# Masks of a maximum pass moved from matmuls into the reduction, score masks grouped, stack loads spread over steps

**Profiler page.** How to read it: one execution, slowest core, us unless ns; L and a number is a source line. 1 busy time by engine, 2 the same in 40 slices (tenths; PEclk the granted TensorE clock), 3 DMA queues, 4 the chain that set the end, 5 groups by cost and what they waited for, 6 DMA issues and landing times.

```text
span 984.9 us, 16295 instructions
## 1 busy us (share of the span) xinstructions
PE 857.3 (87%) x5081; PEld 556.1 (56%) x5081; DVE 663.0 (67%) x1306; ACT 476.1 (48%) x781; POOL 542.2 (55%) x609
## 2 busy tenths in 40 slices
PE   4799489999999959989949898989999999999992
PEld 3577344454444434545424453545567888888882
DVE  7668299888878837888738794947533655566544
ACT  3445200555565535555525665665654534266650
POOL 7967360277757665867818678766212413334432
PEclk9899777999999979999979999999998998999997
DMA  6255998225254964332974322103259921233327
GB/s 216 97 201 197 211 151 98 68 58 132 83 152 103 130 168 113 91 98 80 158 143 119 95 70 71 65 18 109 103 200 238 244 59 44 74 89 103 101 64 256
DMA packets 97594, 119.97 MB, mean 122 GB/s; under 512 B 15399, under 2 KB 78954, under 8 KB 96362
## 3 DMA queue, kind: packets, MB, share of 16 engines
q1 hardware_dynamic: 94110, 110.58, 44.8%
q0 software_dynamic: 3408, 8.43, 2.5%
HBM read 57.92 MB, written 61.97 MB: 122 GB/s over the span
## 4 chain that ended last, share of the span: by engine, by line
PE 42%; issue 26%; POOL 20%; DVE 5%; DMA 4%; ACT 2%; SPq 1%; POOLq 0%; ACTq 0%; DVEq 0%
POOL qkp L911 7%; PE mx L1719 5%; PE st L1813 4%; PE o L1827 4%; POOL avp L948 3%; POOL avp L930 2%; DVE mxp L1360 2%; PE pg L1907 2%; POOL mraw L969 1%; PE pu L1896 1%; PE pg L1908 1%; PE pg L1909 1%; PE pg L1659 1%; PE pg L1661 1%; PE pg L1660 1%
## 5 line engine op out<-in xcount | busy, mean ns | idle before, releaser
L1360 DVE TENSOR_REDUCE mxp<-mx 128x1 f32<-128x512 f32 (+3 forms) x576 | 351.6, 654 | 128.7 <-PE mx L1719 94.7
L1149 ACT ACTIVATE pt<-st 128x1024 f32<-128x1024 f32 (+3 forms) x320 | 275.2, 893 | 175.5 <-PE st L1813 94.4
L1813 PE MATMUL st<-qs,ks 128*128 128x512 f32 (+3 forms) x640 | 210.6, 407 | 52.0 <-ACT pt L1149 37.5
L1719 PE MATMUL mx<-ks,qs 128*128 128x512 f32 (+3 forms) x640 | 249.4, 439 | 4.9 <-DVE mxp L1360 2.7
L1719 PEld LDWEIGHTS mx<-ks,qs 128*128 128x128 f32 x640 | 125.2, 203 | 132.3 <-DVE mxp L1360 104.4
L1813 PEld LDWEIGHTS st<-qs,ks 128*128 128x128 f32 x640 | 119.0, 198 | 83.9 <-ACT pt L1149 51.9
L1827 PE MATMUL o<-pt,v 128*17 128x512 f32 (+3 forms) x1280 | 150.3, 542 | 0.0
L911 POOL TENSOR_TENSOR qkp<-ain 128x256 f32<-128x256 f32 (+1 forms) x64 | 97.3, 1552 | 45.6 <-DMA ain<-sa 45.5
L930 POOL TENSOR_TENSOR avp<-aexp,ain 128x256 f32<-128x256 f32 (+1 forms) x64 | 79.9, 1280 | 73.2 <-ACT aexp L1186 73.2
L948 POOL TENSOR_TENSOR avp<-avp 128x128 f32<-128x128 f32 (+2 forms) x144 | 92.8, 676 | 0.0
L1036 POOL DMA_INDIRECT yrows<-xin,rows x39 | 38.3, 981 | 72.0 <-ACT xin L1238 72.0
(11 more groups left out here) (257 smaller groups left out, 1615.2 us busy)
## 6 DMA issues: line engine op xcount, KB each, us to landing
hrows<-pad SPq DMA_DIRECT2D x17, 1032.0 KB, 9.0
mraw<-wmoe SPq DMA_DIRECT2D x17, 384.0 KB, 3.9
wsp<-mhi SPq DMA_DIRECT2D x17, 384.0 KB, 6.3
wsp<-mraw SPq DMA_DIRECT2D x17, 384.0 KB, 6.3
sa<-asb SPq DMA_DIRECT2D x16, 384.0 KB, 3.1
ain<-sa SPq DMA_DIRECT2D x16, 384.0 KB, 3.3
rows<-hrows SPq DMA_DIRECT2D x39, 129.0 KB, 2.2
qs<-sq SPq DMA_DIRECT2D x18, 256.0 KB
```

The source lines that it names most:

```text
L1149: act.activation(pt[:, s % 2, pr, :, off:CH], st[pr][:, :, off:CH], ACT.Exp).then_inc(exped, 1)
L1360: dve.tensor_reduce(mxp[:, u % 2, r, pairs[0]:pairs[-1] + 1, e, k0 // CH], mx[BANK_AT["piece", i] % 3][:, 0:w * len(pairs)].rearrange("p ( ...
L1719: last = pe.matmul(bank[:, n * w:(n + 1) * w], qs[g % 2][:, pair, e, q0:q0 + P], ks[g % 2][:, pair, k0:k0 + w], start=True, stop=not diagonal)
L1813: last = pe.matmul(st[pr][:, e, off:CH], ks[g % 2][:, pr, kb * P:(kb + 1) * P], qs[g % 2][:, pr, e, c * CH + off:(c + 1) * CH], start=True ...
```

**Starting point.**

| what | value |
|---|---|
| median of 3 runs | 984.35 us (982.09 to 991.09) |
| the profiled execution's own time | 986.73 us |
| span of its trace | 984.9 us |
| mean granted TensorE clock | 0.943 |
| busy PE / DVE / ACT / POOL | 857.3 / 663.0 / 476.1 / 542.2 us |
| same, 350 to 450 us, of 100 us | 88.11 / 75.09 / 54.54 / 73.00 us |
| mask matmuls of the maximum pass, L1722 | 256, 60.2 us busy, 240 ns each |
| mask matmuls of the scores, L1816 | 256, 58.5 us busy, 235 ns each |
| weight loads of the maximum pass, L1719, waiting for the reduction at L1360 | 104.4 us |
| reductions at L1360 waiting for matmuls at L1719 | 94.7 us |

**Computes.**

```python
xn = _layernorm(x, axis=-1)
x = x + _L0_attn_ref(xn, ...) + _L0_ffn_ref(xn, ...)
...
# in _L0_ffn_ref, the part that the change acts on
q, k = _rope(q, k)
scores = jnp.einsum('bqhd,bkhd->bhqk', q, k) * HEAD_DIM ** (-0.5)
causal = jnp.tril(jnp.ones((S, S), bool))
scores = jnp.where(causal[None, None], scores, jnp.finfo(scores.dtype).min)
attn = jax.nn.softmax(scores, axis=-1)
ctx = jnp.einsum('bhqk,bkhd->bqhd', attn, v).reshape(B, S, N_HEADS * HEAD_DIM)
x = x + ctx @ wo
```

**Patch.** In the pieces that cross the diagonal, the maximum is now taken by a VectorE operation that adds a mask (`mmaxw`, float32, zeros and then the triangle) and takes the maximum of the sum, writing the sum back to its bank, once for each pair of a piece; the mask matmul of those pieces is gone. The mask matmuls of the scores follow the score matmuls of both heads. The 13 transfers of a later group's stacks are issued one in each step in place of all at once. The negated rows go from `nmr` straight into the stack by four transfers, in place of one store to DRAM and two loads from there.

```diff
@@ -138,6 +138,7 @@
 MAX_STEP = [-1 if AHEAD >= e else next(s for s in range(NS) if GIVEN[s][-1] >= e) for e in PIECE_END]
 
 
+STACK_PARTS = 12
 ORDER = [EXP_SL + i for i in range(NSH)] + list(range(EXP_SL))
 
 
@@ -246,7 +247,6 @@
         nmt = sb("nmt", [P, 2, CH // P, 8], F32R, s2)
         nmr = sb("nmr", [8, 2, CH], F32, s2)
         cmask = sb("cmask", [P, 2 * P + H * H], F32, s2)
-        mmaxb = sb("mmaxb", [P, P], BF16, s2)
         mstb = sb("mstb", [P, P], BF16, s2)
         zb = sb("zb", [P, CH], BF16, s2)
         pad = sb("pad", [P, ROW], F32, s2)
@@ -270,6 +270,7 @@
         osb = sb("osb", [P, CH], F32, s12)
         orec = sb("orec", [P, CH // P, G], F32, s12)
         ctxs = sb("ctxs", [P, 2, CH // P, G * HD], F32, s12)
+        mmaxw = sb("mmaxw", [P, CH], F32, s12)
         s12.close()
 
         s1 = ExitStack()
@@ -358,7 +359,7 @@
         dnh = sb("dnh", [HALF_I, 2 * NEXP, D], F32R, s3)
         dnl = sb("dnl", [HALF_I, 2 * NEXP, D], F32R, s3)
 
-        sb("spare", [P, 64], F32, s3)
+        sb("spare", [P, 16], F32, s3)
         for i in range(NSH - 2):
             mh[i] = sb(f"mh{i}", [P, 6, P], F32R, s3)[:, :, :]
             ml[i] = sb(f"ml{i}", [P, 6, P], F32R, s3)[:, :, :]
@@ -450,7 +451,6 @@
         nt_ready = sem("nt_ready")
         bn = sem("bn")
         nr_ready = sem("nr_ready")
-        nr_out = [sem(f"nr_out{i}") for i in range(2)]
         nr_in = [sem(f"nr_in{i}") for i in range(4)]
         st_ready = sem("st_ready")
         exped = sem("exped")
@@ -657,19 +657,26 @@
                 sp.wait_ge(xn_done, t + 1)
                 sp.dma_start(sx[:, bass.ds(t, 1), :], xn[:, bass.ds(t, 1), :]).then_inc(sx_out, 16)
 
+            def stack_part(g, n, cols, landed):
+
+                if n == STACK_PARTS:
+                    sp.wait_ge(sz_out, 16)
+
+                    sp.dma_start(qs[g % 2][2 * KROWS:2 * KROWS + 2, :, :, :].bitcast(F32), sz).then_inc(landed, 16)
+                    return
+                b, e = n // 2 % 3, n % 2
+                rows = slice(KROWS * e + HD * b, KROWS * e + HD * b + HD)
+                if n < STACK_PARTS // 2:
+                    piece, base, into = (0, 0, 1)[b], 0, qs[g % 2][rows, :, e, cols]
+                else:
+                    piece, base, into = (0, 1, 0)[b], D, ks[g % 2][rows, :, cols]
+                src = sq[piece][base + 64 * g:base + 64 * g + 64, cols].rearrange("(s e d) n -> e d s n", s=2, e=2)
+                sp.dma_start(into.bitcast(F32), src[e]).then_inc(landed, 16)
+
             def load_stack(g, cols, landed):
 
-                for dst, base, order in ((qs, 0, (0, 0, 1)), (ks, D, (0, 1, 0))):
-                    for b, piece in enumerate(order):
-                        src = sq[piece][base + 64 * g:base + 64 * g + 64, cols].rearrange("(s e d) n -> e d s n", s=2, e=2)
-                        for e in range(2):
-                            rows = slice(KROWS * e + HD * b, KROWS * e + HD * b + HD)
-                            into = qs[g % 2][rows, :, e, cols] if dst is qs else ks[g % 2][rows, :, cols]
-                            sp.dma_start(into.bitcast(F32), src[e]).then_inc(landed, 16)
-                if g >= 2:
-                    sp.wait_ge(sz_out, 16)
-
-                    sp.dma_start(qs[g % 2][2 * KROWS:2 * KROWS + 2, :, :, :].bitcast(F32), sz).then_inc(landed, 16)
+                for n in range(STACK_PARTS):
+                    stack_part(g, n, cols, landed)
 
             def early():
 
@@ -734,20 +741,22 @@
                     if kind == "neg":
 
                         sp.wait_ge(nr_ready, u + 1)
-                        sp.dma_start(sn[u], nmr[:, u % 2, :]).then_inc(nr_out[u % 2], 16)
-                        sp.wait_ge(nr_out[u % 2], 16 * (u // 2 + 1))
                         for e in range(2):
-                            sp.dma_start(qs[g % 2][2 * KROWS:2 * KROWS + 2, :, e, c * CH:(c + 1) * CH].bitcast(F32),
-                                         sn[u, 4 * e:4 * e + 4, :].rearrange("(a b) n -> a b n", a=2)).then_inc(nr_in[u % 4], 16)
+                            for n in range(2):
+                                rows2 = nmr[4 * e + 2 * n:4 * e + 2 * n + 2, u % 2, :]
+                                sp.dma_start(qs[g % 2][2 * KROWS:2 * KROWS + 2, n, e, c * CH:(c + 1) * CH].bitcast(F32), rows2).then_inc(nr_in[u % 4], 16)
                 for u in range(NU):
                     if s == UNIT_LAST[u] + 3:
                         g, c = UNITS[u]
                         sp.wait_ge(ctx_ready, u + 1)
                         sp.dma_start(sc[:, 4 * c:4 * c + 4, 64 * g:64 * g + 64], ctxs[:, u % 2, :, :]).then_inc(ctx_out[u % 2], 16)
-                        if u % NCH == NCH - 1 and g + 2 < NG:
-
-                            sp.wait_ge(av_done, UNIT_LAST[u] + 1)
-                            load_stack(g + 2, slice(0, T), stk_in[g % 2])
+                for g in range(2, NG):
+                    at = s - (UNIT_LAST[(g - 1) * NCH - 1] + 3)
+                    if at == 0:
+
+                        sp.wait_ge(av_done, UNIT_LAST[(g - 1) * NCH - 1] + 1)
+                    if 0 <= at <= STACK_PARTS:
+                        stack_part(g, at, slice(0, T), stk_in[g % 2])
                 if s == EARLY_AT - 3:
 
                     sp.wait_ge(av_done, STACKS_FREE)
@@ -792,7 +801,7 @@
             for i in range(2):
                 sp.wait_ge(ctx_out[i], 16 * NU // 2)
             for i in range(4):
-                sp.wait_ge(nr_in[i], 32 * NU // 4)
+                sp.wait_ge(nr_in[i], 64 * NU // 4)
             sp.wait_ge(hb_fill, 16 * (HROWS // (8 * P)))
             sp.wait_ge(sd_read, side_use["proj_b", 1] + 1)
             load_chunk(2)
@@ -1151,7 +1160,7 @@
             def neg_rows(u):
                 act.wait_ge(nt_ready, u + 1)
                 if u >= 2:
-                    act.wait_ge(nr_out[u % 2], 16 * (u // 2))
+                    act.wait_ge(nr_in[(u - 2) % 4], 64 * ((u - 2) // 4 + 1))
                 act.activation(nmr[:, u % 2, :], mx[BANK_AT["neg", u] % 3][0:8, :], ACT.Copy).then_inc(nr_ready, 1)
 
             for s in range(-1, NS + 3):
@@ -1325,7 +1334,8 @@
                     dve.wait_ge(c_in, 16 * 3)
                     dve.wait_ge(id_in, 16)
                     dve.tensor_copy(identb[:, :], ident)
-                    dve.tensor_copy(mmaxb[:, :], cmask[:, 0:P])
+                    dve.memset(mmaxw[:, 0:CH - P], 0.0)
+                    dve.tensor_copy(mmaxw[:, CH - P:CH], cmask[:, 0:P])
                     dve.tensor_copy(mstb[:, :], cmask[:, P:2 * P]).then_inc(cst_bf, 1)
 
                 dve.wait_ge(biased, t + 1)
@@ -1352,14 +1362,21 @@
 
 
             def take_max(i):
-                u, r, pairs, e, k0, w, _ = PIECES[i]
+                u, r, pairs, e, k0, w, diagonal = PIECES[i]
+                bank = mx[BANK_AT["piece", i] % 3]
                 dve.wait_ge(mx_ready, i + 1)
                 if u >= 2:
 
                     dve.wait_ge(nm_step, 2 * (u - 2) + 1)
-                dve.tensor_reduce(mxp[:, u % 2, r, pairs[0]:pairs[-1] + 1, e, k0 // CH],
-                                  mx[BANK_AT["piece", i] % 3][:, 0:w * len(pairs)].rearrange("p (s k) -> p s k", k=w),
-                                  AX.X, ALU.max).then_inc(mx_read, 1)
+                if diagonal:
+
+                    for n, pair in enumerate(pairs):
+                        last = dve.tensor_tensor_reduce(bank[:, n * w:(n + 1) * w], bank[:, n * w:(n + 1) * w], mmaxw[:, CH - w:CH], 1.0, 3.0 * NEG,
+                                                        ALU.add, ALU.max, mxp[:, u % 2, r, pair:pair + 1, e, k0 // CH])
+                    last.then_inc(mx_read, 1)
+                else:
+                    dve.tensor_reduce(mxp[:, u % 2, r, pairs[0]:pairs[-1] + 1, e, k0 // CH],
+                                      bank[:, 0:w * len(pairs)].rearrange("p (s k) -> p s k", k=w), AX.X, ALU.max).then_inc(mx_read, 1)
 
             def negate(u):
                 c = UNITS[u][1]
@@ -1371,7 +1388,7 @@
                 if u >= 2:
                     dve.wait_ge(nt_ready, u - 1)
 
-                dst = nmt[:, u % 2, :, :].rearrange("p r (e a s) -> p r e a s", e=2, a=2)
+                dst = nmt[:, u % 2, :, :].rearrange("p r (e s a) -> p r e a s", e=2, a=2)
                 src = nmx[:, :, :, :].rearrange("p r s e -> p r e s")
                 dve.tensor_copy(dst[:, :, :, 0, :], src).then_inc(nm_step, 1)
                 dve.wait_ge(nm_step, 2 * u + 2)
@@ -1717,10 +1734,7 @@
                 q0 = c * CH + r * P
                 for n, pair in enumerate(pairs):
                     last = pe.matmul(bank[:, n * w:(n + 1) * w], qs[g % 2][:, pair, e, q0:q0 + P],
-                                     ks[g % 2][:, pair, k0:k0 + w], start=True, stop=not diagonal)
-                    if diagonal:
-                        last = pe.matmul(bank[:, (n + 1) * w - P:(n + 1) * w], identb[:, :], mmaxb[:, :],
-                                         start=False, stop=True)
```

(25 more changed lines are left out.)

**After the run.** The edit saved 3.5% of the run time.

| | before | after |
|---|---|---|
| median of 4 runs | 984.65 us (982.09 to 991.09) | 950.24 us (948.11 to 953.71) |
| ratio, 95% interval | | 0.9651 (0.9601 to 0.97) |
| profiled execution, its span | 986.73, 984.9 us | 948.11, 946.3 us |
| mean granted clock | 0.943 | 0.942 |

A forecast was written before the change was run, and what follows sets the result against it. In the attention steps neither the matrix nor the vector engine alone was the bound; each counted in part. Masks near even, transfers about 12 us: 984 minus 12 gives 972 us, 8 times in 10 between 957 and 990.

The forecast's parts named there:

- nothing net from the masks: Attention steps: 13 us of added VectorE work on the path against 12 us of matrix-engine relief, so the masks come out near even.
- the one wait that was counted: Scores starting at 509.45 us, after 12.90 us idle, needed a negated row set stored at 480.02 behind 12 stack transfers.
- the transfers' term: Stack loads: spread loads and a direct transfer take away nearly all of one 12.90 us wait, about 12 us.
- VectorE's price: Maximum pass: fused operations replace plain reductions, 33 us more vector-engine work, 0.4 of it, 13 us, on the path.
- TensorE's relief: Maximum pass: 256 mask matmuls removed at 0.04 to 0.1 us each, 10 to 25 us issue time; 12 us counted.
- Grouping the score masks: Score steps: issuing both heads' score masks together may give 2 or 3 us more.
- The rival that VectorE would put nearly all its 33 us on the path: At group starts VectorE already paces and the removed masks were hidden: 996 us; slower by over 1% had chance 0.14.

**Why the prediction missed: one stall in two was counted.**

The forecast was 972 us (957 to 990): 12 us from the transfers and nothing net from the masks. Measured were 950.24 us. The direction was right, and so was the mechanism of the one wait that was counted; three sizes were not.

**Main cause of the outcome.** A bulk load of 13 transfers stood in the one queue ahead of small, urgent ones. With the transfers' part alone the kernel took 961.65 us against 984.34, 22.7 of the 34.4 us. Spreading the load one transfer in each step gave most or all of that by itself (18.4 us by the medians, 968.0 against 986.44; by the ratios, 0.9783 and 0.9789, all); sending the negated rows directly with the load still in bulk gave about 14 us. The two add up to 32 us and give 22.7 together, since both shorten the same two waits. The Trainium skill, "DMA: Bandwidth & Descriptors", section "Queues, rings and completion order", says that an engine takes the descriptors of a ring in their order. The traces agree: the store of 16 KB was waited for 26 us behind the load and under 2 us with the load spread, for the same rows.

**The step that failed: the size of the transfers' term.** The forecast said that spreading takes away one wait of 12.90 us, "the other row transfers are early enough". That term measured 22.7 us. There were two stalls of one cause. Only one carried the name of the rows' transfer. In the other SyncE stood 26 us on the store of the rows and asked late for expert weights, ScalarE waited 14.51 us for these, and TensorE's wait of 12.00 us was put down to ScalarE's exponential. The waits of TensorE before had it in sight, in the row above the one used:

```profile
PE st L1813 <- ACT pt L1149: 37.5, 32, 12.0
PE st L1813 <- DMA qs<-sn: 13.9, 2, 12.9
```

A single longest wait of 12.0 us where the other 31 average 0.8 us ((37.5 − 12.0) / 31) is no wait for an exponential of 1 us. Followed one engine on, it leads to the same queue. Sending the rows directly did not free that one: the weights went out only 2.4 us earlier, since SyncE then waited 13.2 us for a store of earlier weights behind the same load. It was the bulk load that had to be broken up. Without the two stalls the two units took 27.9 us less in the kernel with the transfers' part alone. About 10.6 us of it came back in the next unit, where the maximum pass waited 3.85 us for the last part of the spread stack and then ran at the lower clock. How much of the 10.6 us is that wait, the clock, or maximum work that the stall had covered before is open. In the changed kernel the loss in that unit is 3.8 us.

**VectorE's price was set too high.** The forecast had 33 us more work and 13 of them on the path. With the masks of the maximum pass alone moved, the lengths of the maximum operations added up to 49.4 us more, but VectorE's busy time rose by 12.8 us (663.0 to 675.8). Single lengths came out as expected or longer: 716 ns for 512 columns, 143 ns for the readout where 82 had been assumed. But the recorded lengths overlap. Timeline after:

```profile
372.10 0.43 DVE L1374 CUSTOM_DVE_ANT_0 mx<-mx,mmaxw 128x256 f32<-128x256 f32 x1 [0.42 <-PE mx L1736]
372.45 0.14 DVE L1374 DVE_READ_ACCUMULATOR2_ANT mxp<- 128x1 f32 x1
372.45 0.47 DVE L1374 CUSTOM_DVE_ANT_0 mx<-mx,mmaxw 128x256 f32<-128x256 f32 x1
```

The second operation starts 0.35 us after the first, not 0.43 + 0.14. The forecast added lengths on VectorE, after it had rightly taken spacing on TensorE. The added work fell into gaps: idle time before the maximum operations went from 128.7 to 108.0 us. None of it can be seen in the time. The changed kernel with the mask matmuls of the maximum pass put back took 957.46 us, and it has all of VectorE's added work; the kernel with the transfers' part alone has none of it and took 961.65 us. The two differ otherwise in the grouped score masks only, which gave 2.9 us alone, so the added work cost nothing that stands out of the runs' spread. The Trainium skill, "VectorE: DVE Perf Modes", section "Two Vector instructions with no wait between them", says that an operation that gives out its accumulator is two instructions. The trace shows both, in the same number, 256 each.

**TensorE's relief was smaller than counted.** The forecast had 10 to 25 us of issue time, 0.04 to 0.1 us for each mask matmul, and counted 12 us. Putting the 256 mask matmuls back into the changed kernel cost about 7.2 us, 0.028 us each, below the 0.04 us by which the next matmul starts after a mask in the trace of before; nothing of the estimate for weight load and broken accumulation on top shows in it. The forecast left out the clock: without these matmuls TensorE ran more of its time at the lower level. The mean granted clock was 0.931 to 0.942 against 0.945 to 0.955 with them back, and 0.923 to 0.933 against 0.936 to 0.950 where they alone were moved. So 7.2 us is the relief less what that cost, and no run takes the two apart. The transfers' part raised the clock (0.953 to 0.956), which would explain why the two profiled executions agree, 0.943 before and 0.942 after. The masks' move came out at a gain of 6.2 us (978.12 against 984.34), since its price on VectorE was nearly nothing; the forecast had it even. Grouping the score masks gave 2.9 us, in the forecast's 2 or 3, though its interval (0.9939 to 1.0004) reaches no change.

**The sum.** 22.7 + 6.2 + 2.9 = 31.8 us from parts measured singly, against 34.4 us for the whole. The rest is within the intervals of the runs, and the parts are not wholly apart: with the masks of the maximum pass alone moved, 3.5 of the 8.8 us that its trace had gained by the last unit's end lay in the second of the two units with a stall, where the wait for the rows was shorter (10.1 us against 12.9). The rival that VectorE would put nearly all its 33 us on the path, for 996 us, is refuted: with that work alone added and the mask matmuls gone the kernel took 978.12 us.

**What to carry to other kernels.**

Before a wait is priced, list every long single wait of the bottleneck engine, and follow each to the queue or engine at its root: one cause can show under the names of several. Ask too whether a reader is there: the longest wait of SyncE's queue here, 26.9 us on an early store of such rows, cost next to nothing. Bulk loads on an in-order queue should go out in parts between the small transfers, early enough for their first reader. Work for an engine with idle gaps is priced by the spacing of its starts, not by the sum of its lengths.

**What the runs showed of the hardware.**

- An issue on SyncE can itself stand still while the transfers are behind: of 30 issues of `ks<-sq` after the change the median took 0.424 us and one took 13.16 us, with the DMA engines busy for 0.99 to 1.08 of the time in the windows around it. In all four kernels with the load spread the longest such issue took 12.6 to 14.5 us; in the four with the load in bulk none of the 30 took over 0.48 us. What it stood on is not shown. It came ahead of the last part of the stack and of the weights, issued at 358.12 and 357.27, for which the unit behind the first stall then waited; whether it made that wait was not tested.

```profile
337.50 13.16 SPq L674 DMA_DIRECT2D ks<-sq  x1
```

- Without anything to do for 12 us TensorE fell to a granted clock of 0.50 in the windows view of the kernel before, 1.2 GHz. From 356 to 360 us, when it was busy throughout again, the clock was still 0.50, and 1.00 from 361 us, so a stall costs more than its length.

```profile
348.00:356.00 8.00, 0.52 (x3) 0.52 (x3) 0.00 (x0) 1.81 (x3) 2.97 (x3) 0.50 0.67 201
```
